# Middle stage of a four-part image kernel: band matrices split beforehand, odd row pairs, and all two-tensor operations on VectorE

### Which function is being tuned?

```python
y = einsum("bhwc,cd->bhwd", x, Wf) + bf
q, ctx, gates = y[..., :C], y[..., C:2 * C], y[..., 2 * C:]
ctx_all = 0
for l, k in enumerate((k0, k1, k2)):
    ctx = gelu(dwconv_same(ctx, k))
    ctx_all = ctx_all + ctx * gates[..., l:l + 1]
ctx_global = gelu(mean(ctx, axis=(1, 2), keepdims=True))
ctx_all = ctx_all + ctx_global * gates[..., 3:]
modulator = einsum("bhwc,cd->bhwd", ctx_all, Wh) + bh
```

### What was edited?

Band matrices: the set-up stage now parts the taps into high and low (once, ScalarE and GpSimd) and stores both in DRAM; the first stage widens both into bands_d, which has twice the rows, and does it four widening transfers per step of its loop instead of 56 in a row at its start. The middle stage loads high and low matrices straight into float32r tiles. Odd row pairs: level 0 reads its plane with rows paired as (odd, even) instead of (even, odd), by two shifted loads, and so needs two band matrices for its 3x3 taps instead of three. Loads are issued level by level, when the matrices of the level are free. GpSimd has no work in the middle stage: the three gate products and the parting of the input that it had are VectorE's, whose order within a channel is new. The operations on VectorE that parted the matrices are gone, as are those of ScalarE.

```diff
-NMAT = tuple(2 * o + 1 for o in OFFS)
-MAT0 = tuple(sum(NMAT[:l]) for l in range(NL))
-MATS = sum(NMAT)
+NMAT = tuple(2 * o + 1 - (l == 0) for l, o in enumerate(OFFS))
...
-    bands_d = nc.dram_tensor("bands_d", (C, HW, ZALL, HW), F32).ap()
+    parts_d = nc.dram_tensor("parts_d", (C, 2 * ZALL, ZLEN), F32).ap()
+    bands_d = nc.dram_tensor("bands_d", (C, HW, 2 * ZALL, HW), F32).ap()
...
+                pool.wait_ge(taps_hi, 1)
+                pool.tensor_tensor(taps_parts[:, 1, :], taps[:], taps_parts[:, 0, :], ALU.subtract).then_inc(taps_lo, 1)
+            @block.scalar
+            def _(act):
+                act.wait_ge(taps_in, 16)
+                act.activation(taps_parts[:, 0, :], taps[:], ACT.Copy).then_inc(taps_hi, 1)
...
+                sp.dma_start(taps[:], a["taps"].rearrange("c r z -> c (r z)")).then_inc(taps_in, 16)
...
+                sp.wait_ge(taps_lo, 1)
+                sp.dma_start(parts_d.rearrange("c r z -> c (r z)"), taps_parts[:].bitcast(F32).rearrange("c s z -> c (s z)"))\
+                  .then_inc(parts_stored, 16)
                 sp.wait_ge(codes_stored, 16)
+                sp.wait_ge(parts_stored, 16)
...
+            WIDEN = 4
...
-                with sp.Fori(0, HW) as at:
-                    src = a["taps"].rearrange("c r z -> (c r) z")[:, bass.ds(at, HW)].rearrange("(c r) z -> c r z", c=C)
+                def widen(at):
+                    src = parts_d.rearrange("c r z -> (c r) z")[:, bass.ds(at, HW)].rearrange("(c r) z -> c r z", c=C)
                     sp.dma_start(bands_d[:, bass.ds(HW - 1 - at, 1), :, :].rearrange("c w r z -> c (w r) z"), src)\
                       .then_inc(bands_stored, 16)
                 reload(0)
...
                     reload(t)
                     store_context(t - 1)
                     store_stream(t)
+                    for i in range(WIDEN):
+                        widen(WIDEN * (t - 1) + i)
+                for at in range(WIDEN * (T - 3), HW):
+                    widen(at)
...
-            mats = [sb(f"mats{i}", [RPW, MATS, RPW], ctx=ph) for i in (0, 1)]
-            mats_hi = [[sb(f"mats_hi{l}_{i}", [RPW, NMAT[l], RPW], F32R, ctx=ph) for i in (0, 1)] for l in range(NL)]
-            mats_lo = [[sb(f"mats_lo{l}_{i}", [RPW, NMAT[l], RPW], F32R, ctx=ph) for i in (0, 1)] for l in range(NL)]
+            mats = [[sb(f"mats{l}_{i}", [RPW, 2, NMAT[l], RPW], F32R, ctx=ph) for i in (0, 1)] for l in range(NL)]
...
-                def load(k, b):
-                    for l, r in enumerate(RADII):
-                        for par in (0, 1):
-                            row = ZROW0[l] + r + 2 - 2 * OFFS[l] - par
-                            src = bands_d[bass.ds(k, 1), :, row:row + 2 * NMAT[l], :]
-                            dst = mats[b][HW * par:HW * par + HW, MAT0[l]:MAT0[l] + NMAT[l], :]
-                            sp.dma_start(dst.rearrange("p m w -> p (m w)"), src.rearrange("c p r z -> p (c r z)"))\
-                              .then_inc(mats_in[b], 16)
-                    sp.dma_start(src0[b][:], ctx_d[bass.ds(k, 1)].rearrange("c p b j -> p (c b) j"))\
-                      .then_inc(src_in[b], 16)
-                def reload(k, b):
-                    sp.wait_ge(rest_lo, k + 1)
-                    sp.wait_ge(input_lo, k + 1)
-                    load(k + 2, b)
+                def load_mats(k, b, l):
+                    r = RADII[l]
+                    for par in (0, 1):
+                        row = ZROW0[l] + r + 2 - 2 * OFFS[l] - par + (l == 0)
+                        src = bands_d[bass.ds(k, 1)].rearrange("c p (s r) z -> (c p) s r z", s=2)[:, :, row:row + 2 * NMAT[l], :]
+                        dst = mats[l][b][HW * par:HW * par + HW, :, :, :].bitcast(F32)
+                        sp.dma_start(dst.rearrange("p s m w -> p s (m w)"), src.rearrange("p s r z -> p s (r z)"))\
+                          .then_inc(mats_in[l][b], 16)
+                def load_input(k, b):
+                    flat = src0[b][:].rearrange("p b j -> p (b j)")
+                    plane = ctx_d[bass.ds(k, 1)].rearrange("c p b j -> p (c b j)")
+                    sp.dma_start(flat[0:HW, 1:B * JP], plane[HW:RPW, 0:B * JP - 1]).then_inc(src_in[b], 16)
+                    sp.dma_start(flat[HW:RPW, :], plane[0:HW, :]).then_inc(src_in[b], 16)
                 def store(k, b):
-                    sp.wait_ge(gated_ready, k + 1 + 2)
+                    sp.wait_ge(gated_ready, k + 1)
                     sp.dma_start(gated_d[bass.ds(k, 1)].rearrange("c p b j -> p (c b) j"), acc[b][:])\
                       .then_inc(gated_stored[b], 16)
-                load(0, 0)
-                load(1, 1)
-                reload(0, 0)
-                reload(1, 1)
-                with sp.Fori(0, C // 2 - 2) as i:
-                    reload(2 * i + 2, 0)
-                    store(2 * i, 0)
-                    reload(2 * i + 3, 1)
-                    store(2 * i + 1, 1)
+                def channel(k, b, ahead=3, back=True):
+                    if ahead >= 3:
+                        sp.wait_ge(input_lo, k + 2)
+                        load_input(k + 3, 1 - b)
+                    if ahead >= 2:
+                        sp.wait_ge(dw_done[1], NB * k + NB)
+                        load_mats(k + 2, b, 1)
+                    if ahead >= 3:
+                        sp.wait_ge(dw_done[0], NB * k + 2 * NB)
+                        load_mats(k + 3, 1 - b, 0)
+                    if back:
+                        store(k - 1, 1 - b)
+                    if ahead >= 2:
+                        sp.wait_ge(dw_done[2], NB * k + NB)
+                        load_mats(k + 2, b, 2)
...
-                def level(k, b, l):
+                def level(k, b, l, i):
+                    pe.wait_ge(mats_in[l][b], 32 * (i + 1))
                     if l == 0:
-                        pe.wait_ge(first_lo, k + 1)
                         pe.wait_ge(input_lo, k + 1)
-                    else:
-                        pe.wait_ge(rest_lo, k + 1)
                     for h in range(NB):
                         if l > 0:
                             pe.wait_ge(lo_ready[l - 1], NB * k + h + 1)
                         for o in range(NMAT[l]):
                             j = PADJ + OFFS[l] - o
                             hi, lo = (lev[l][b][:, half(h), j:j + RP] for lev in (lev_hi, lev_lo))
-                            for n, (m, x) in enumerate(((mats_hi, hi), (mats_lo, hi), (mats_hi, lo))):
-                                ins = pe.matmul(bank[NB * l + h][0:RPW, 0:IH * RP], m[l][b][:, o, :], x,
+                            for n, (part, x) in enumerate(((0, hi), (1, hi), (0, lo))):
...
-            @block.gpsimd
...
-                def channel(k, b, ahead=2, back=True):
-                    pool.wait_ge(gated_ready, k + 1)
-                    pool.wait_ge(gelu_done[1], NB * k + NB)
-                    pool.tensor_tensor(part[0][b][:], gel[1][b][:], gates[:, :, 1, :], ALU.mult).then_inc(part_ready[0], 1)
-                    if back:
-                        gate_global(k - 1, 1 - b)
-                    if ahead == 2:
-                        split_input(k + 2, b)
-                    pool.wait_ge(gelu_done[2], NB * k + NB)
-                    pool.tensor_tensor(part[1][b][:], gel[2][b][:], gates[:, :, 2, :], ALU.mult).then_inc(part_ready[1], 1)
...
-                def sum_up(k, b):
-                    v.wait_ge(first_gated, k + 1)
-                    for l in range(NL):
-                        v.wait_ge(part_ready[l], k + 1 + 2)
-                        if l > 0:
-                            v.wait_ge(sum_step, NL * k + l)
-                        v.tensor_tensor(acc[b][:], acc[b][:], part[l][b][:], ALU.add).then_inc(sum_step, 1)
-                    v.wait_ge(sum_step, NL * k + NL)
-                    v.sem_inc(gated_ready, 1)
+                def gate(k, b, l):
+                    v.wait_ge(gelu_done[l], NB * k + NB)
+                    v.tensor_tensor(part[l - 1][:], gel[l][b][:], gates[:, :, l, :], ALU.mult).then_inc(part_ready[l - 1], 1)
+                def gate_global(k, b):
+                    v.wait_ge(whole_ready, k + 1)
+                    v.tensor_tensor(part[2][:], gates[:, :, NL, :], whole[b][:].unsqueeze(2).broadcast_to([RPW, B, RP]),
+                                    ALU.mult).then_inc(part_ready[2], 1)
+                def add(k, b, l):
+                    v.wait_ge(part_ready[l - 1], k + 1 + 2)
+                    if l == 1:
+                        v.wait_ge(first_gated, k + 1)
+                    else:
+                        v.wait_ge(sum_step, 2 * k + l - 1)
+                    v.tensor_tensor(acc[b][:], acc[b][:], part[l - 1][:], ALU.add)\
+                     .then_inc(gated_ready if l == NL else sum_step, 1)
+                def column_sums(k, b):
+                    v.wait_ge(gelu_done[2], NB * k + NB)
+                    v.tensor_reduce(colsum[b][:], gel[2][b][:], AX.X, ALU.add).then_inc(colsum_ready, 1)
```

(128 more changed lines are left out.)

3 lines of the change are left out of this document (removed).

### Where does the old version spend its time?

How to read it: one execution, slowest core, us unless ns; L and a number is a source line. 1 busy time by engine, 2 the same in 40 slices (tenths; PEclk the granted TensorE clock), 3 DMA queues, 4 the chain that set the end, 5 groups by cost and what they waited for, 6 DMA issues and landing times. The chain is left out here.

```text
span 5094.5 us, 88209 instructions
## 1 busy us (share of the span) xinstructions
PE 4305.0 (85%) x28871; PEld 3066.3 (60%) x28871; DVE 4094.3 (80%) x7581; ACT 2126.2 (42%) x3923; POOL 2788.8 (55%) x1762
## 2 busy tenths in 40 slices
PE   2799899888888988987989989996787888887885
PEld 2577777777777777775667767774343333333431
DVE  4687787877878777775998988885788888888896
ACT  1444444444444444432444444443443443443441
POOL 2443444444444444442555555552688888888887
PEclk9899999999999999998999999998898998988996
DMA  6510011111111111012222222221334334334332
GB/s 118 101 41 27 28 41 41 29 41 41 41 41 41 41 41 41 18 38 78 78 81 82 81 78 80 78 85 41 73 61 79 71 56 81 68 56 81 68 56 42
DMA packets 504175, 301.35 MB, mean 59 GB/s; under 512 B 457600, under 2 KB 471936, under 8 KB 497664
## 3 DMA queue, kind: packets, MB, share of 16 engines
q1 hardware_dynamic: 390912, 271.04, 19.8%
q0 software_dynamic: 112896, 25.74, 5.8%
HBM read 190.12 MB, written 128.24 MB: 62 GB/s over the span
## 5 line engine op out<-in xcount | busy, mean ns | idle before, releaser
L1679 POOL DMA_INDIRECT y_out<-codes_d,code x768 | 1197.0, 1559 | 274.7 <-issue 184.0
L512 POOL TENSOR_TENSOR prob<-prob,top 98x784 f32<-98x784 f32 x256 | 384.7, 1503 | 692.6 <-DVE top L806 692.6
L1494 PE MATMUL psum<-codes,x_s 64*128 64x512 f32 x1536 | 507.0, 741 | 213.6 <-DVE code L1778 208.1
L1081 PE MATMUL psum<-lev_hi,mats_hi 112*112 112x448 f32 x1408 | 566.8, 403 | 25.8 <-DVE mats_lo L1205 25.8
L520 POOL TENSOR_TENSOR prob<-prob,inv 98x784 f32<-98x784 f32 x256 | 381.7, 1512 | 350.4 <-DVE inv L827 350.4
L1081 PE MATMUL psum<-lev_hi,mats_lo 112*112 112x448 f32 x1408 | 562.8, 400 | 0.0
L1081 PE MATMUL psum<-lev_lo,mats_hi 112*112 112x448 f32 x1408 | 561.9, 399 | 0.0
L1778 DVE FIND_INDEX8 code<-best,psum 128x8 uint32<-128x512 f32 x784 | 535.3, 692 | 0.0
L1771 DVE MAX8 best<-psum 128x8 f32<-128x512 f32 x784 | 505.8, 687 | 28.8 <-issue 17.3
L575 ACT ACTIVATE prob_t<-psum 98x392 f32<-98x392 f32 x512 | 227.3, 494 | 637.9 <-PE psum L659 637.9
L637 PE MATMUL psum<-k_heads,q_diag 128*98 128x196 f32 x2048 | 396.7, 338 | 103.7 <-ACT k_heads L561 52.7
(11 more groups left out here) (192 smaller groups left out, 9684.2 us busy)
## 6 DMA issues: line engine op xcount, KB each, us to landing
ctx_d<-ctx_t SPq DMA_DIRECT2D x16, 1792.0 KB, 11.1
src<-ctx_d SPq DMA_DIRECT2D x64, 448.0 KB, 3.7
x_in<-in_x SPq DMA_DIRECT2D x16, 1568.0 KB, 7.3
resid_d<-x SPq DMA_DIRECT2D x16, 1568.0 KB, 5.8
gated_d<-acc SPq DMA_DIRECT2D x64, 392.0 KB, 2.9
x_in<-resid_d SPq DMA_DIRECT2D x16, 1568.0 KB
g_in<-gated_d SPq DMA_DIRECT2D x16, 1568.0 KB, 15.4
out<-y_out SPq DMA_DIRECT2D x16, 1536.0 KB
```

Source lines behind the costliest of these rows:

```text
L512: pool.tensor_tensor(rows[h], rows[h], top[b][:, cols[h]].unsqueeze(2).broadcast_to([2 * TOK, HSC, TOK]), ALU.subtract).then_inc(less_top, 1)
L1081: ins = pe.matmul(bank[NB * l + h][0:RPW, 0:IH * RP], m[l][b][:, o, :], x, start=(o == 0 and n == 0), stop=(o == NMAT[l] - 1 and n == 2))
L1494: pe.matmul(banks[m], x_s[g % 2][p, k, :], codes[p, :], start=True, stop=False)
L1679: pool.indirect_dma_start(dst, None, codes_d, bass.IndirectOffsetOnAxis(ap=code[j % RING][m][:, 0:1], axis=0), compute_op=ALU.add).then_in ...
```

### How long did it take before?

| what | value |
| --- | --- |
| time, median of 3 runs | 5101.41 us (5097.93 to 5108.83) |
| the profiled execution, its own time | 5096.29 us |
| its span | 5094.5 us |
| busy over the span: TensorE, VectorE, ScalarE, GpSimd | 85%, 80%, 42%, 55% |
| mean granted TensorE clock | 0.929 |
| first and last VectorE add into acc seen in the stretch 2100 to 3200 us | 2403.6 and 3196.1 us |
| in 2600 to 3200 us: TensorE waits, at the matmul for the mean, for VectorE's column sums | 55.9 us, 33 times |
| in 2600 to 3200 us: GpSimd instructions, and channels (66 band matmuls and one for the mean each) | 137, some 34.5 |
| DMA queue of the program (q1) | 390912 packets, 271.04 MB |

### What was predicted before the run?

The prediction took TensorE and VectorE, both nearly full, to bound the middle stage, with TensorE's 14.3 us per channel above VectorE's 12.4 afterwards. It summed 5101 - 192 - 8 = 4901 us and predicted 4900 us, 4850 to 4975.

### Did it help?

Faster: a run takes 4.0% less time than it did.

The changed kernel takes 4898.27 us (median of 4 runs, 4893.7 to 4901.4), the kernel before 5102.16 us beside it: a ratio of 0.9599 (95% interval 0.9582 to 0.9615). The profiled execution has a span of 4896.6 us, 197.9 us less than before.

The account below looks back on a forecast made before the run.

Parts of the forecast that it names:

- bound by TensorE and VectorE together: Middle stage before the change: both engines nearly full, busy 542.71 and 534.03 of 600 us.
- the wait at the matmul for the mean: Middle stage: TensorE waits mostly at the mean, because VectorE brings the column sums last.
- 60 band matmuls and the one for the mean would take 14.3 us: Middle stage, per channel: TensorE's work after the change, with 60 band matmuls instead of 66, put at 14.3 us.
- the price of a matmul, 0.235 us: Middle stage: TensorE's busy time over its matmuls before the change, 542.71/2310 = 0.235 us each.
- 192 us forecast: Middle stage: saving over 64 channels, each going from 17.4 to 14.4 us.
- an operation of 896 elements costs VectorE 1.09 us once GpSimd is idle: Middle stage: all seven VectorE operations of that size put at 1.09 us with GpSimd idle.
- 12.4 us per channel, as forecast: Middle stage: VectorE's operations per channel after the change sum to 12.4 us, under TensorE's 14.3.
- 0.1 us of waits: Middle stage, per channel: added because VectorE's last results come about when TensorE wants them.
- forecast 8 us shorter: First stage and set-up: dealing out the widening gives back some 15 us; doubled widening and longer set-up take about 7.
- The low TensorE share of 100 to 200 us: First stage: TensorE busy 69 us against 90 per 100 us later, while widening took 93% of the DMA engines.
- the widening dealt out over the steps: First stage: spreading the widening was to give back some 15 us.
- the rival that had been named: First stage: doubled widening holds up loads and stores, adding some 200 us; with a slower middle stage 5240 us; slower 0.06.

### Why was the prediction right, and where its steps were off?

The forecast was 4900 us, the measured time 4898.27 us. That it came out so near is luck: two misses of 43 and 45 us, in the middle and in the first stage, cancelled. Either alone would have stayed inside the stated 4850 to 4975 us.

The main cause of the outcome is in the middle stage: it became 234.6 us shorter (1117.3 to 882.7 us from first to last band matmul), because TensorE has fewer matmuls per channel, 60 band matmuls for 66, and in the steady part of the stage works through them without a single wait (13.65 us per channel for 17.66). That TensorE sets the stage's length now is shown by putting the third band matrix of the 3x3 convolution (level 0) back, which cost 83 us, 1.38 us per channel for six matmuls, with TensorE busy in all of a 600 us window either way. Two other parts had to be there for TensorE to be fed: giving the three gate products and the parting of the input back to GpSimd cost 41 us, and parting the matrices in the stage again, with their loads in time, 45 us. Measured in the middle stage alone, the three parts undone one at a time come to 87 + 49 + 53 = 189 us of the 234.6 us. The other 46 us show only in the kernel before, where VectorE had both the parting and GpSimd's hold-ups at once; no run undid both together. VectorE's new order within a channel and the issuing of loads level by level were kept in every run, so what they are worth is not known and may be part of this remainder.

- That the middle stage is bound by TensorE and VectorE together, and that the wait at the matmul for the mean is VectorE's doing, was right: 1.65 us of waits per channel before, none after.
- That 60 band matmuls and the one for the mean would take 14.3 us was too much: they take 13.65 us. The step that missed is the price of a matmul, 0.235 us, which was read from a stretch in which TensorE stood for 1.6 us in every channel and had a granted clock of 0.95. Without the waits the clock was 1.00 and the price 0.220 us. 62 x 0.0147 us x 64 channels are 58 us, more than the whole miss of 43 us in this stage (192 us forecast, 235 measured). The forecast counted the matmul for the mean once, where the traces have two records of it; that took 15 us off its total for the kernel after and so hid a part of the miss.
- That an operation of 896 elements costs VectorE 1.09 us once GpSimd is idle was right (1.08), and so was reading it from the least of the durations and not from their mean. VectorE's operations added up to 12.4 us per channel, as forecast; it was busy for 11.6 us, because an operation starts 0.08 us before the one ahead of it ends. That GpSimd causes the long durations was shown by adding work to it that nobody reads: with that alone the kernel took 5325.07 us, with adds at 1.87 us on average.
- That 0.1 us of waits would be left was right as far as it matters: none were.
- The first stage was forecast 8 us shorter and was 37 us longer. Two steps failed there. The low TensorE share of 100 to 200 us was put down to the widening that filled the DMA engines, but with those engines idle TensorE was busy for 72 us instead of 69 and began 817 matmuls instead of 820: that stretch gave nothing back. Its waits there are the same in both traces, 22.1 us for ScalarE's k_heads and 6.3 us for VectorE's xw. And the widening dealt out over the steps was given no place of its own in the step: it ran just where the engines start a new one. With the four widening transfers of each step issued 38 us later, behind the store of the context instead of behind the store of the stream, and with the same bytes, the kernel took 4865.01 us, 33 us less. That is the rival that had been named (the widening holds the first stage up), at less than a fifth of its size of 200 us. It did not act through the loads and stores, as that rival had it: no engine's wait in the first stage's steps is put down to one. What it acts through stays open.

### What carries over to other kernels?

Price an operation on VectorE by its least duration and look for the GpSimd operation beside its long ones; taking work from GpSimd can make VectorE faster even though it gets that work: with the three products and the parting of the input on GpSimd, VectorE's operations came to 14.5 us per channel, with them on VectorE itself to 12.4 us. Price a matmul from a stretch without waits. At a granted clock of 1.00 one took 0.224 us with waits in every channel and 0.220 us without; where the waits were 1.7 us long the clock was 0.95 on average and the price 0.2355 us, where they were 0.8 us or less it stayed at 1.00. So taking waits away can give more than their sum. And choose where in the step of a loop bulk transfers are issued, and behind what a load stands in its queue: 33 us hung on which side of one store four transfers per step stood, and 334 us on one load per channel that stood behind a store.

### What did the runs show that had not been expected?

Spare work on GpSimd of four operations per channel made the kernel 427 us slower, with VectorE held up by 7.2 us per channel, TensorE standing for 10.6 us in every other one, and its granted clock at 0.83. GpSimd's real work, with the same number of operations and sizes, cost 41 us. The hold-up was nearly the same in both: by mean durations 7.3 us per channel with the spare work, 6.6 us with the real work, and 6.5 us in the kernel before. What differs is VectorE's own work. With the real work back on GpSimd, VectorE no longer makes the products, and 7.9 us of its own and the hold-up are 14.5 us, little more than TensorE's 13.65 us; with the spare work it makes them as well, and the sum is 19.7 us. And in the first stage TensorE stood for 3 us at the start of a step with nothing named in the trace, 5 us with the DMA engines 72% busy.
